# Scores in two-part fp32r on half-height row tiles, with quad 0's rows projected and quad 1's selected, in place of three-part bf16 rows stacked by transfers

## The chip, the cores and the metric

One Trainium2 chip, 8 NeuronCores. Each core runs the same program on one of the 8 sequences; nothing passes between cores. The metric is the device time in microseconds of the slowest core.

## What is computed

The input is x of 8 x 512 x 256 in f32. For one sequence the reference, cut to what matters:

```python
q, k, v = heads(x @ Wq.T), heads(x @ Wk.T), heads(x @ Wv.T)     # 16 heads of 16
s = einsum('htd,hsd->hts', q, k) / 4
e = exp(s - max(s, axis=-1))
att = (einsum('hts,hsd->htd', e, v) / (sum(e, -1) + 1e-8)) @ Wo.T + bo
x = layernorm(x + att)
h = silu(x @ wg.T / 127) * (x @ wu.T / 127)                     # 768 hidden
x = layernorm(x + h @ wd.T / 127)
```

Wq and Wk are scaled by 8, so scores are large and need more than one bf16 part, and the row maxima have to be taken out before the exp.

## The kernel before, in words

A quad is four heads, a unit is one quad by one half (256) of the queries; there are 8 units. A tile of maxima is one head by 128 queries by all 512 keys: 8 tiles for each unit.

**Projections (L612 to L623).** q and k are projected for heads 0 to 7 and 8 to 15 (`m` 0 and 1) with fp32r matmuls; weights and x are each split into a high and a low fp32r part, so a bank takes 6 matmuls of 512 columns. ACT writes the first bf16 part of each bank (L420), DVE the rest, the second and the third (L485 to L506), POOL those of `m` 1 (L352 to L359). `Q_TERMS` and `K_TERMS` say which part of q meets which part of k; six pairs of 16 rows give K of 96 (`KQ`), and three rows more for the maximum give 99 (`KM`).

**Stacks.** The parts have 8 heads side by side on the partitions; a score wants the six parts of one head below each other. `stack` (L295) moves them by DMA into `qk`: 13 transfers on SP (`SP_STACKS`), 4 on POOL (`POOL_STACKS`). PE waits for all of `m` 0 before the first maximum and for all of `m` 1 before unit 2 (L640 to L643).

**Order.** `build_order` (L97) writes one list of events, and each engine walks through its own part of it; engines work in order and wait on semaphores. In step s stand two tiles of maxima (`rowmax`, PE L646, DVE L515, a ring of three PSUM banks `rm_ps`) and, 8 steps later (`LAG`), two score tiles of 2 heads (`score`, PE L682, two banks `sc_ps`; exp on ACT L437). Every second step has the products with v of two key tiles (`product`, L697; four heads side by side in column tiles of 32). `keep_warm` (L654) is a matmul on zeros.

**The maxima's way.** When a unit's 8 tiles are done POOL splits the maxima into three bf16 parts (`split_max`, L377 to L382); PE turns them (`turn_max`, L662) two tiles into the next unit, DVE copies the turned rows (L522), SP sends them into the last three rows of q in `qk` (L331), and the unit's first score waits for that (`mrow_in`, L674). Keys have ones in these rows (L324).

**The end.** `BETWEEN` places the turning of outputs, division, output projection and first layernorm of half 0 among the steps; `TAIL` is the order of the rest: half 1's attention end, both halves' feed-forward, the second layernorm.

## Time and profile before

| | |
|---|---|
| time of 3 runs | 123.4 us median (123.09 to 123.93) |
| the profiled execution | 123.51 us; its span on the slowest core 121.7 us |
| spans of the eight cores | 119.7 to 121.7 us |
| busy in the span | PE 97.2, PE's weight loads 58.6, DVE 76.1, ACT 55.4, POOL 34.3 us |

The profile is one execution on its slowest core (core 3). The span runs from the first instruction to the last; the time has 1.8 us more around it. The chain of waits is followed back from the last instruction, at each step to what released it. PE is TensorE's matmuls, PEld its weight loads, SPq the sequencer of SyncE that issues transfers. The page's share of busy time is a mean over stages with other limits, so the stages are read one by one.

### The profile page before, as it was taken

What the parts mean: (1) busy time and instruction counts of PE and PEld (TensorE: products, weight loads), DVE (VectorE), ACT (ScalarE), POOL (GpSimd) and SP (SyncE); (2) the same over time, 40 slices, a digit from 0 to 9 for tenths busy, and PEclk for the clock granted to TensorE, in tenths of its full rate; (3) what the DMA queues carried; (4) which work ended last, traced back from release to release, by engine and by line L of the source; (5) the groups of instructions that cost most, each with busy time, mean ns of one, the idle gap of its engine ahead of it and who ended that gap; (6) DMA issues with size and microseconds to landing.
All of it is one profiled execution on the core that took longest, in us unless ns stands there. A gap on an engine that the chain in (4) does not pass through costs nothing.

```text
span 121.7 us, 1995 instructions; the slowest of 8 cores (119.7 to 121.7 us)
## 1 busy us (share of the span) xinstructions
PE 97.2 (80%) x737; PEld 58.6 (48%) x737; DVE 76.1 (63%) x151; ACT 55.4 (46%) x105; POOL 34.3 (28%) x75
## 2 busy tenths in 40 slices
PE   6599960009982699999999999999888999899910
PEld 2276840003220343454445444557454799799900
DVE  5555910007996274788877779793631498876672
ACT  4245350000000363767878676685898353355200
POOL 5002599000043300514222130502300006265840
PEclk9999998555999657999999999999999999999995
DMA  2886999999996310050505033060000000000004
GB/s 89 251 152 259 145 120 130 123 109 121 111 111 65 84 51 2 0 130 4 125 12 130 6 71 66 3 128 0 7 0 0 0 5 0 0 0 5 0 2 170
DMA packets 7412, 8.48 MB, mean 70 GB/s; under 512 B 603, under 2 KB 6251, under 8 KB 7403
## 3 DMA queue, kind: packets, MB, share of 16 engines
q1 hardware_dynamic: 4555, 5.47, 28.0%
q0 software_dynamic: 2848, 2.88, 12.5%
q8 instruction: 6, 0.10, 0.4%
q14 instruction: 3, 0.02, 0.1%
HBM read 4.59 MB, written 0.52 MB: 42 GB/s over the span
## 4 chain that ended last, share of the span: by engine, by line
PE 55%; DMA 20%; DVE 10%; ACT 5%; SPq 3%; issue 2%; POOL 1%; POOLq 1%; DVEq 0%; ACTq 0%
PE pv_ps L697 14%; PE sc_ps L682 13%; DMA qk<-parts 10%; PE rm_ps L646 10%; DMA wqk_in<-wqk 5%; DMA qk<-mrows 4%; DVE negmax L515 4%; ACT e L437 3%; PE fi_ps L767 3%; PE rm_ps L784 2%; PE rm_ps L767 2%; PE sc_ps L767 2%; SPq L305 1%; PE sc_ps L735 1%; PE fi_ps L735 1%
## 5 line engine op out<-in xcount | busy, mean ns | idle before, releaser
L515 DVE TENSOR_REDUCE negmax<-rm_ps 128x1 f32<-128x512 f32 x64 | 40.9, 684 | 23.8 <-PE rm_ps L646 23.8
L437 ACT ACTIVATE e<-sc_ps 128x512 f32<-128x512 f32 x60 | 33.6, 598 | 35.2 <-PE sc_ps L682 33.5
L646 PE MATMUL rm_ps<-qk 96*128 96x512 bf16 x64 | 26.9, 420 | 10.1 <-DMA qk<-parts 10.1
L682 PE MATMUL sc_ps<-qk 99*128 99x256 bf16 x120 | 23.9, 288 | 4.8 <-DMA qk<-mrows 3.3
L682 PEld LDWEIGHTS sc_ps<-qk 99*128 99x128 bf16 x120 | 9.2, 100 | 18.2 <-ACT e L437 8.2
L697 PE MATMUL pv_ps<-e,v 128*32 128x256 f32 x256 | 17.9, 396 | 0.0
L377 POOL TENSOR_TENSOR mparts<-negmax,zeros 128x8 bf16<-128x8 f32 x8 | 1.5, 193 | 48.6 <-DVE negmax L515 48.6
L646 PEld LDWEIGHTS rm_ps<-qk 96*128 96x128 bf16 x64 | 6.7, 105 | 15.6 <-issue 11.7
L697 PEld LDWEIGHTS pv_ps<-e,v 128*32 128x32 f32 x256 | 6.8, 112 | 8.2 <-issue 5.0
L402 POOL TENSOR_TENSOR hl<-hf,hh 128x512 fp32r<-128x512 f32 x6 | 7.8, 1294 | 4.7 <-ACT hh L409 4.6
L654 PE MATMUL fi_ps<-zeros 128*128 128x512 bf16 x18 | 7.6, 430 | 0.0
L396 POOL TENSOR_TENSOR veps<-mv,eps_ln 128x2 f32<-128x2 f32 x4 | 0.9, 216 | 18.1 <-DVE mv L585 18.0
L305 POOL DMA_DIRECT2D qk<-parts x4 | 2.3, 580 | 9.8 <-ACT parts L409 8.5
L409 ACT ACTIVATE hh<-hf 128x512 fp32r<-128x512 f32 x6 | 3.8, 630 | 2.7 <-DVE hf L562 2.7
L409 ACT ACTIVATE oT<-pv_ps 128x256 f32<-128x256 f32 x8 | 3.1, 383 | 3.6 <-PE pv_ps L697 3.5
L602 PE MATMUL rm_ps<-zeros 128*128 128x512 bf16 x7 | 3.2, 630 | 1.2 <-DVE zeros L468 1.2
L409 ACT ACTIVATE wqkh<-wqk_in 128x256 fp32r<-128x256 f32 (+1 forms) x3 | 1.4, 483 | 4.9 <-DMA wqk_in<-wqk 4.9
L621 PE MATMUL fi_ps<-xh,wqkh 128*128 128x512 f32 x4 | 2.5, 633 | 1.3 <-ACT wqkh L409 1.3
L522 DVE COPY mrows<-rm_ps 16x256 bf16<-16x256 bf16 x8 | 2.2, 270 | 2.1 <-PE rm_ps L662 2.1
L593 DVE TENSOR_SCALAR x<-res,mv,rstd 128x256 f32<-128x256 f32 x4 | 2.4, 645 | 1.6 <-POOL rstd L398 1.6
L482 DVE TENSOR_TENSOR wqkl<-wqk_in,wqkh 128x256 fp32r<-128x256 f32 (+1 forms) x3 | 1.5, 512 | 2.7 <-ACT wqkh L409 2.7
L581 DVE BATCH_NORM_STATS2 stats<-res 128x6 f32<-128x256 f32 x8 | 3.0, 410 | 0.0
(161 smaller groups left out, 168.9 us busy)
## 6 DMA issues: line engine op xcount, KB each, us to landing
qk<-parts SPq DMA_DIRECT2D x7, 256.0 KB, 16.2
qk<-parts SPq DMA_DIRECT2D x6, 128.0 KB, 8.2
wgT<-wg POOLq DMA_DIRECT2D x2, 384.0 KB, 4.1
wuT<-wu POOLq DMA_DIRECT2D x2, 384.0 KB, 3.7
wdT<-wd POOLq DMA_DIRECT2D x2, 384.0 KB, 4.1
x_in<-xT SPq DMA_DIRECT2D x2, 256.0 KB, 3.4
wvo_in<-wvo SPq DMA_DIRECT2D x2, 256.0 KB, 5.7
xb<-x_tok SPq DMA_DIRECT2D x1, 512.0 KB, 7.7
```

The source lines that it names most:

```text
L305: eng.dma_start(qk[DH * row:DH * (row + 1), HM * m:HM * (m + 1), operands, :], parts[:, m, at[0]:at[-1] + 1:max(at[-1] - at[0], 1), :]).th ...
L402: nc.gpsimd.tensor_tensor(h_tiles(hl, half, k), ffn_slot(hf, half, k), h_tiles(hh, half, k).bitcast(F32), ALU.subtract).then_inc(hl_done, 1)
L409: return nc.scalar.activation(dst, src, ACT.Copy)
L437: nc.scalar.activation(flat(e[:, a % RING, 2 * b:2 * b + 2, :]), score_bank(2 * a + b)[0], ACT.Exp, scale=DH ** -0.5).then_inc(exp_done, 1)
L515: nc.vector.tensor_reduce(negmax[:, u % 2, i // 4, i % 4:i % 4 + 1], rm_ps[:, n % RM_BANKS, :], AX.X, ALU.max, negate=True).then_inc(rm_fr ...
L581: last = nc.vector.bn_stats(stats[:, n, t, :], res[:, half, t, :])
L602: mm(rm_ps[:, 0, :], zeros[:, 0:P], zeros[:, :], start=True, stop=True)
L646: mm(rm_ps[:, n % RM_BANKS, :], qs[0:KQ, h, t * P:(t + 1) * P], ks[0:KQ, h, :], start=True, stop=True).then_inc(rm_full, 1)
L654: mm(fi_ps[:, 0, :], zeros[:, 0:P], zeros[:, :], start=True, stop=True)
L682: last = mm(bank[:, j * TH:(j + 1) * TH], ks[0:KM, h, kt * P:(kt + 1) * P], qs[0:KM, h, TH * half:TH * (half + 1)], start=True, stop=True)
L697: last = mm(pv_ps[VC * j:VC * (j + 1), 0:TH], v1[:, kt, 4 * quad + j, :], e[:, a % RING, j, :], start=(kt == 0), stop=(kt == TT - 1), tile ...
L767: last = mm(ffn_banks(half, k)[which][:, i * TH:(i + 1) * TH], (wgT, wuT)[which][:, c, g * P:(g + 1) * P], part[:, half, c, :], start=(q = ...
```

## The change

Scores and maxima take q and k in two fp32r parts (high, low): three blocks of 16 rows (high by high, high by low, low by high) make K of 48, with the maximum's rows 51. Two heads stand in `qk` at rows 0 and 64 (`rows_of`, a group each), so `qk` has 8 slots. The heads come there in three ways:

- quad 0: the weights are copied four times side by side (`own_h`, `own_l`), so the projection gives the blocks in place; ACT copies the high part, and DVE writes high or low by a column of 0 and -1 (`low_rows`);
- quad 1: projected once, split (the low part is made on PE by a matmul with minus the identity, `low`), then selected into place by matmuls with 0/1 matrices (`select`, `choice`), and copied by ACT;
- quads 2 and 3: projected and split between the maxima, then stacked by 24 transfers.

`AFTER` says what stands on PE behind each of the first 16 maxima. Unit 1 is now quad 0's second half (`UNIT_ORDER`). In a step the maximum stands ahead of the score, and their heads lie in different groups. The maxima's rows go by two transfers for each unit, one for each group. x's first half is loaded from ACT's queue; wo, x by token and the bias are loaded behind unit 2's row. The ones are sent by ACT. `wvol` is made on POOL. `th`, `hf` and `y` lie in `wqk_in`, `wvo_in` and `x_in`. `BETWEEN` has half 0's end 0 to 4 steps later (output projection after step 33, before 31).

The diff, cut to its core (order, layout, stacks):

```diff
-Q_TERMS = (0, 0, 0, 1, 2, 1)
-K_TERMS = (2, 1, 0, 0, 0, 1)
-KQ = DH * len(Q_TERMS)
+
+
+GROUPS = 2
+SLOTS = H // GROUPS
+ROWS = 64
+KQ = 3 * DH
+KM = KQ + 3
 MR = 16
-KM = KQ + 3
+Q_LOW, K_LOW = 2, 0
...
-W_CUTS = ((0, slice(0, 1)), (0, slice(1, 2)), (1, slice(0, 2)))
-
-Q_ONLY, K_ONLY, BOTH = slice(0, 1), slice(1, 2), slice(0, 2)
-SP_STACKS = (((0, Q_ONLY), (1, Q_ONLY), (3, Q_ONLY), (4, BOTH), (3, K_ONLY), (1, K_ONLY), (0, K_ONLY)),
-             ((2, BOTH), (3, BOTH), (4, BOTH), (1, BOTH), (5, BOTH), (0, BOTH)))
-POOL_STACKS = ((2, Q_ONLY), (5, Q_ONLY), (2, K_ONLY), (5, K_ONLY))
...
+HIGH_BLOCKS, LOW_BLOCKS = (slice(0, 2), slice(1, 3)), (slice(Q_LOW, Q_LOW + 1), slice(K_LOW, K_LOW + 1))
+HIGH_STACKS = [(block, which, group) for block, which in ((0, 0), (1, 0), (1, 1), (2, 1)) for group in range(GROUPS)]
+LOW_STACKS = [(block, which, group) for block, which in ((Q_LOW, 0), (K_LOW, 1)) for group in range(GROUPS)]
+UNIT_ORDER = ((0, 0), (1, 0), (0, 1), (0, 2), (0, 3), (1, 1), (1, 2), (1, 3))
 FFN_LOADS = 6
...
+AFTER = {
+    0: [("project", 2, 0)],
+    1: [("low", 1)],
+    2: [("project", 2, 1)],
+    3: [("select", 0)],
+    4: [("select", 1)],
+    5: [("low", 2), ("select", 2)],
+    6: [("project", 3, 0)],
+    7: [("select", 3)],
+    8: [("project", 3, 1)],
+    9: [("low", 3), ("values", 0)],
+    10: [("keep_warm", 1)],
+    11: [("values", 1)],
+    12: [("keep_warm", 1)],
+    13: [("values", 2)],
+    14: [("keep_warm", 1)],
+    15: [("values", 3)],
+}
...
-        if s == 0:
-            order.append(("keep_warm", 2))
         for b in range(2):
-            if 0 <= a < RM_STEPS:
-                order.append(("score", a, b))
             if s < RM_STEPS:
                 n = 2 * s + b
                 order.append(("rowmax", n))
-                if a < 0:
-                    order.append(("keep_warm", 1))
+                order += AFTER.get(n, [])
...
+            if 0 <= a < RM_STEPS:
+                order.append(("score", a, b))
...
-        parts = sb("parts", [P, MT, 2 * 3, T], BF16)
-        rest = sb("rest", [P, 2, T], F32)
-        qk = sb("qk", [KM, H, 2, T], BF16)
+        parts = sb("parts", [P, QUADS - 1, 2, T], F32R)
+
+        high = parts[:, 1:3, :, :].rearrange("p n r t -> p (n r) t")
+        qk = sb("qk", [P, SLOTS, 2, T], F32R)
...
-        mrows = sb("mrows", [MR, 2, TH], BF16)
+        mrows = sb("mrows", [MR, 2, TH], F32R)
...
             u, i = divmod(n, TILES_U)
             half, quad = unit(u)
-            return u, 4 * quad + i % 4, HT * half + i // 4, i
-
-        def part_of(k, n):
-
-            return parts[:, k // 2, 3 * (k % 2) + n, :]
+            group, g, t = 1 - i % 2, i // 2 % 2, i // 4
+            return u, group, 2 * quad + g, HT * half + t, t, 2 * group + g
+
+        def rows_of(group, n):
+            return slice(ROWS * group, ROWS * group + n)
+
...
+
+            return k // 2, 1 - k % 2, (sc_ps, fi_ps)[k // 2][:, k % 2, :]
+
+        def four_times(w, c):
+
+            return w[:, c, :].rearrange("p (h d) -> p h d", d=DH).unsqueeze(2).broadcast_to([P, 2 * 4, 4, DH])
+
+        def by_head(w, c):
+            return w[:, c].rearrange("p k n -> p (k n)").rearrange("p (h r d) -> p h r d", r=4, d=DH)
+
+        def own_columns(w, c, slot, which):
+            return w[:, c, 2 * which + slot, :]
...
-        def stack(eng, m, row, operands, done):
-
-            chosen = range(2)[operands]
-            for which in chosen:
-                part = (Q_TERMS, K_TERMS)[which][row]
-                if part == 0:
-                    eng.wait_ge(p1_done, 2 * m + which + 1)
-                else:
-                    eng.wait_ge((p2_done, p3_done)[part - 1][m], which + 1)
-            at = [3 * which + (Q_TERMS, K_TERMS)[which][row] for which in chosen]
-            eng.dma_start(qk[DH * row:DH * (row + 1), HM * m:HM * (m + 1), operands, :],
-                          parts[:, m, at[0]:at[-1] + 1:max(at[-1] - at[0], 1), :]).then_inc(done, 16)
+        def stack(eng, done, n, block, which, group):
+            low = block == (Q_LOW, K_LOW)[which]
+            eng.wait_ge(pl_done if low else ph_done, n)
+            first = ROWS * which + 2 * DH * group
+            eng.dma_start(qk[ROWS * group + DH * block:ROWS * group + DH * (block + 1), 2 * n:2 * n + 2, which, :].bitcast(F32),
+                          parts[first:first + 2 * DH, n - 1, 1 if low else 0, :].bitcast(F32)).then_inc(done, 16)
...
+            sp.dma_start(wqk_in[:, 0], wqk[:, 0]).then_inc(wqk_landed[0], 16)
+            sp.dma_start(x_in[:, 1, :], xT[:, 1, :]).then_inc(x_landed[1], 16)
+            sp.dma_start(wqk_in[:, 1], wqk[:, 1]).then_inc(wqk_landed[1], 16)
+            sp.dma_start(wqk_in[:, 2:4], wqk[:, 2:4]).then_inc(wqk_landed[2], 16)
...
+            for move in HIGH_STACKS:
+                stack(sp, stacked[0], 2, *move)
             for u in range(UNITS):
                 half, quad = unit(u)
                 sp.wait_ge(rm_free, RM_AT["turn_max", u] + 1)
-                sp.dma_start(qs[KQ:KM, 4 * quad:4 * quad + 4, TH * half:TH * (half + 1)],
-                             mrows[0:12, u % 2, :]).then_inc(mrow_in[u], 16)
+                if u == 0:
+                    sp.wait_ge(rows_done, 4)
+                for group in range(GROUPS):
+                    first = ROWS * group + KQ
+                    sp.dma_start(qs[first:first + 3, 2 * quad:2 * quad + 2, TH * half:TH * (half + 1)].bitcast(F32),
+                                 mrows[6 * group:6 * group + 6, u % 2, :].bitcast(F32)).then_inc(mrow_in[u], 16)
+                if u == 0:
+                    for move in LOW_STACKS:
+                        stack(sp, stacked[0], 2, *move)
+                elif u == 1:
+                    for move in LOW_STACKS:
+                        stack(sp, stacked[1], 3, *move)
+                elif u == 2:
+                    sp.dma_start(wvo_in[:, 1], wvo[:, 1]).then_inc(wo_landed, 16)
+                    sp.dma_start(xb[:, :, :], x_tok).then_inc(tok_landed, 16)
+                    sp.dma_start(bo_rows[:, :], bo.broadcast_to([P, D])).then_inc(bo_landed, 16)
...
+                    nc.gpsimd.tensor_tensor(part[2], rest, part[1], ALU.subtract).then_inc(m_split, 1)
+                    if u == 0:
+                        for move in HIGH_STACKS:
+                            stack(pool, pool_stacked, 3, *move)
```

POOL's preparation, then ACT's and DVE's start and PE's first products:

```diff
+            pool.wait_ge(zero_done, 1)
+            pool.wait_ge(id_done, 2)
+            nc.gpsimd.tensor_tensor(minus_ident[:, :], zeros[:, 0:P], ident[:, :], ALU.subtract).then_inc(minus_done, 1)
+            nc.gpsimd.memset(choice[:, :, :, :, :].bitcast(F32), 0.0).then_inc(blank_done, 1)
+            pool.wait_ge(blank_done, 1)
+            rows_of_part = ident[:, :].rearrange("p (w g d s) -> p w s g d", w=2, g=GROUPS, s=2)
...
+                for s in range(2):
+                    for part, blocks in enumerate((HIGH_BLOCKS[which], LOW_BLOCKS[which])):
+                        for b in range(blocks.start, blocks.stop):
+                            nc.gpsimd.tensor_tensor(by_block(choice[:, which, s, part, :])[:, :, b, :],
+                                                    rows_of_part[:, which, s],
+                                                    zeros[:, 0:GROUPS * DH].rearrange("p (g d) -> p g d", g=GROUPS),
+                                                    ALU.add).then_inc(choice_done, 1)
+            pool.wait_ge(wqkh_done, 2)
+            nc.gpsimd.tensor_tensor(wqkl[:, 2:4], wqk_in[:, 2:4], wqkh[:, 2:4].bitcast(F32), ALU.subtract).then_inc(wqkl_pool_done, 1)
+            pool.wait_ge(wvoh_done, 1)
+            nc.gpsimd.tensor_tensor(wvol[:, 0], wvo_in[:, 0], wvoh[:, 0].bitcast(F32), ALU.subtract).then_inc(wvol_done, 1)
```

```diff
+            act.dma_start(x_in[:, 0, :], xT[:, 0, :]).then_inc(x_landed[0], 16)
+            act.wait_ge(wqk_landed[0], 16)
+            for c in range(CT):
+                copy(by_head(own_h, c),
+                     four_times(wqk_in[:, 0], c)).then_inc(own_h_done, 1)
+            act.wait_ge(x_landed[1], 16)
+            copy(xh[:, 1, :], x_in[:, 1, :]).then_inc(xh_done[1], 1)
+            act.wait_ge(wqk_landed[1], 16)
+            copy(wqkh[:, 1], wqk_in[:, 1]).then_inc(wqkh_done, 1)
+            for k in range(4):
+                act.wait_ge(rows_full, k + 1)
+                copy(high[:, k, :], own_rows(k)[2]).then_inc(high_done, 1)
+                if k == 1:
+                    act.wait_ge(wqk_landed[2], 16)
+                    copy(wqkh[:, 2:4], wqk_in[:, 2:4]).then_inc(wqkh_done, 1)
+            act.wait_ge(part_full, 1)
+            copy(parts[:, 0, 0, :], part_bank(1)).then_inc(ph_done, 1)
+            act.wait_ge(wv_landed, 16)
+            copy(wvoh[:, 0], wvo_in[:, 0]).then_inc(wvoh_done, 1)
 
             for event in ORDER:
-                if event[0] == "score":
...
+                if event[0] == "project" and event[2] == CT - 1:
+                    n = event[1]
+                    act.wait_ge(part_full, n)
+                    if n == 2:
+                        act.wait_ge(rows_done, 4)
+                    copy(parts[:, n - 1, 0, :], part_bank(n)).then_inc(ph_done, 1)
+                elif event[0] == "low":
+                    n = event[1]
+                    act.wait_ge(low_full, n)
+                    copy(parts[:, n - 1, 1, :], part_bank(n)).then_inc(pl_done, 1)
+                elif event[0] == "select":
+                    k = event[1]
+                    slot, which, bank = chosen_rows(k)
+                    act.wait_ge(chosen_full, k + 1)
+                    copy(qk[:, slot, which, :], bank).then_inc(chosen_done, 1)
+                    if k == 3:
+                        act.wait_ge(ones_done, 1)
+                        act.wait_ge(rows_done, 4)
+                        act.wait_ge(chosen_done, 4)
+                        for group in range(GROUPS):
+                            first = ROWS * group + KQ
+                            act.dma_start(ks[first:first + 3, :, :].bitcast(F32), ones[:, :].bitcast(F32).unsqueeze(1).broadcast_to([3, SLOTS, T]))\
...
+            for k in range(4):
+                slot, which, bank = own_rows(k)
+                dve.wait_ge(high_done, k + 1)
+                nc.vector.scalar_tensor_tensor(qk[:, slot, which, :], high[:, k, :].bitcast(F32), low_rows[:, which:which + 1],
+                                               bank, ALU.mult, ALU.add).then_inc(rows_done, 1)
 
...
+            terms = [(own_h, xh), (own_h, xl), (own_l, xh)]
+            for c in range(CT):
+                for k in range(4):
+                    slot, which, bank = own_rows(k)
                     for n, (w, x) in enumerate(terms):
                         if k == 0:
                             pe.wait_ge(xh_done[c], 1) if x is xh else pe.wait_ge(xl_done, c + 1)
-                        pe.wait_ge(wqkh_done if w is wqkh else wqkl_done, cut + 1)
-                        last = mm((fi_ps, sc_ps)[m][:, which, :], w[:, m, which, c, :], x[:, c, :],
-                                  start=(c == 0 and n == 0), stop=(c == CT - 1 and n == len(terms) - 1))
-                last.then_inc(qk_full, 1)
-
-            pe.wait_ge(wvol_done, 1)
-            pe.wait_ge(r_done, 2)
```

What the change moves, as rows of the programs. First PE from the first maximum on; before, with matmuls on zeros between:

```order
L654 MATMUL fi_ps<-zeros 128x512 x2
L646 MATMUL rm_ps<-qk 128x512
L654 MATMUL fi_ps<-zeros 128x512
L646 MATMUL rm_ps<-qk 128x512
L654 MATMUL fi_ps<-zeros 128x512
L646 MATMUL rm_ps<-qk 128x512
```

And now (L733 is a projection, L752 the low part, L764 a selection, L797 a maximum):

```order
L797 MATMUL rm_ps<-qk 128x512
L733 MATMUL sc_ps<-xh,wqkh 128x512
L733 MATMUL sc_ps<-xl,wqkh 128x512
L733 MATMUL sc_ps<-xh,wqkl 128x512
L797 MATMUL rm_ps<-qk 128x512
L752 MATMUL pv_ps<-parts,minus_ident 128x512
L797 MATMUL rm_ps<-qk 128x512
L733 MATMUL sc_ps<-xh,wqkh 128x512
L733 MATMUL sc_ps<-xl,wqkh 128x512
L733 MATMUL sc_ps<-xh,wqkl 128x512
L797 MATMUL rm_ps<-qk 128x512
L764 MATMUL fi_ps<-parts,choice 128x512 x2
```

The projections of later quads and the selections have moved from ahead of the maxima, or come anew, to stand between them. Second, PE from one group of products to the next; before:

```order
L697 MATMUL pv_ps<-e,v 32x256 x8
L682 MATMUL sc_ps<-qk 128x256 x2
L646 MATMUL rm_ps<-qk 128x512
L682 MATMUL sc_ps<-qk 128x256 x2
L646 MATMUL rm_ps<-qk 128x512
L682 MATMUL sc_ps<-qk 128x256 x2
L646 MATMUL rm_ps<-qk 128x512
L682 MATMUL sc_ps<-qk 128x256 x2
L646 MATMUL rm_ps<-qk 128x512
L697 MATMUL pv_ps<-e,v 32x256 x8
```

And now:

```order
L846 MATMUL pv_ps<-e,v 32x256 x8
L797 MATMUL rm_ps<-qk 128x512
L831 MATMUL sc_ps<-qk 128x256 x2
L797 MATMUL rm_ps<-qk 128x512
L831 MATMUL sc_ps<-qk 128x256 x2
L797 MATMUL rm_ps<-qk 128x512
L831 MATMUL sc_ps<-qk 128x256 x2
L797 MATMUL rm_ps<-qk 128x512
L831 MATMUL sc_ps<-qk 128x256 x2
L846 MATMUL pv_ps<-e,v 32x256 x8
```

Each maximum has gone from behind its score pair to ahead of it. Third, SP's queue behind the loads; before:

```order
L305 DMA qk<-parts 16x8x512 x3
L305 DMA qk<-parts 16x8x1024
L305 DMA qk<-parts 16x8x512 x3
L305 DMA qk<-parts 16x16x512 x2
L305 DMA qk<-parts 16x8x1024
L305 DMA qk<-parts 16x16x512 x3
L331 DMA qk<-mrows 3x4x256 x8
```

And now:

```order
L361 DMA qk<-parts 16x2x512 x8
L383 DMA qk<-mrows 3x2x256 x2
L361 DMA qk<-parts 16x2x512 x4
L383 DMA qk<-mrows 3x2x256 x2
L361 DMA qk<-parts 16x2x512 x4
L383 DMA qk<-mrows 3x2x256 x2
L392 DMA wvo_in<-wvo 128x512
```

The first maxima rows have moved from behind all stacks to between them, and are two transfers each.

## Rows read from the trace of the kernel before

**Rows 1.** The chain of waits in order of time: start us, us, what

```profile
14.67 12.36 DMA qk<-parts
...
30.34 4.88 DVE negmax L515 x8
...
35.44 5.03 DMA qk<-mrows
...
40.59 0.59 PE sc_ps L682 x2
```

**Rows 2.** Windows: stretch, busy PE PEld DVE ACT POOL, granted clock, DMA share, GB/s

```profile
27.00:30.30 3.30, 3.14 (x8) 1.19 (x9) 2.08 (x3) 0.00 (x0) 0.00 (x0) 0.50 1.11 120
...
40.50:48.00 7.50, 7.41 (x38) 3.21 (x39) 4.34 (x7) 3.58 (x6) 0.26 (x1) 0.54 0.24 55
...
61.20:67.80 6.60, 6.42 (x62) 3.10 (x61) 5.20 (x9) 4.81 (x9) 1.42 (x5) 1.00 0.27 63
```

**Rows 3.** The chain of waits later on, at three starts, and eight fp32r matmuls

```profile
48.96 0.38 PE sc_ps L682 x2
...
75.31 0.38 PE sc_ps L682 x2
...
95.45 1.11 PE fi_ps L767 x8
...
107.65 0.94 PE fi_ps L767 x8
```

**Rows 4.** Timeline, 55 to 65 us: start us, us, engine, line, operation, idle before

```profile
55.52 0.13 PEld L682 LDWEIGHTS sc_ps<-qk 99*128 99x128 bf16 x2 [0.54 <-issue]
...
58.06 0.28 PE L662 MATMUL rm_ps<-identb,mparts 128*16 128x128 bf16 x2
...
59.07 0.70 SPq L331 DMA_DIRECT2D qk<-mrows  x1
...
59.91 1.07 PE L697 MATMUL pv_ps<-e,v 128*32 128x256 f32 x16
...
61.40 2.30 ACT L437 ACTIVATE e<-sc_ps 128x512 f32<-128x512 f32 x4 [0.90 <-PE sc_ps L682]
...
62.11 0.13 PEld L682 LDWEIGHTS sc_ps<-qk 99*128 99x128 bf16 x2 [0.54 <-DMA qk<-mrows]
62.14 0.38 PE L682 MATMUL sc_ps<-qk 99*128 99x256 bf16 x2 [0.18 <-ACT e L437]
...
62.80 0.38 PE L646 MATMUL rm_ps<-qk 96*128 96x512 bf16 x1
...
63.11 1.07 PE L697 MATMUL pv_ps<-e,v 128*32 128x256 f32 x16
...
64.65 0.28 PE L662 MATMUL rm_ps<-identb,mparts 128*16 128x128 bf16 x2
```

**Rows 5.** Timeline of the first loads and projections

```profile
3.48 0.43 DVE L473 CAST xh<-x_in 128x512 fp32r<-128x512 f32 x1 [0.87 <-DMA x_in<-xT]
...
5.09 0.42 ACT L409 ACTIVATE wqkh<-wqk_in 128x256 fp32r<-128x256 f32 x1 [3.07 <-DMA wqk_in<-wqk]
...
5.84 0.63 ACT L409 ACTIVATE xh<-x_in 128x512 fp32r<-128x512 f32 x1 [0.34 <-DMA x_in<-xT]
...
6.21 0.63 PE L621 MATMUL fi_ps<-xl,wqkh 128*128 128x512 f32 x1
...
6.64 0.63 PE L621 MATMUL fi_ps<-xh,wqkl 128*128 128x512 f32 x1
```

**Rows 6.** Groups by form (busy us, mean ns), and issues of qk's transfers (ns min/median/max)

```profile
L409 ACT ACTIVATE parts<-sc_ps 128x512 bf16<-128x512 f32 x2 | 1.2, 597 | 1.8 <-PE sc_ps L621 1.8
...
L490 DVE TENSOR_TENSOR rest<-sc_ps,parts 128x512 f32<-128x512 f32 x2 | 1.3, 682 | 0.0
```

```profile
L305 SPq DMA_DIRECT2D qk<-parts x13: 547/587/1175, 10.8 to 20.2; - x13
L331 SPq DMA_DIRECT2D qk<-mrows x8: 697/698/757, 35.4 to 85.5; - x8
```

313 lines of the change are left out of this document (174 added, 139 removed).

## Prediction

> **What bounds the kernel now.** I read four views: the chain of waits in order of time, the windows, the timeline of one pair of steps in the middle, and the durations by form. The reader is to see three stretches.
>
> The start: after the projections the chain is one transfer piece, 14.67 to 27.03, of 12.36 us: the last stacks of bf16 parts [rows 1]. Only then do maxima run. Eight of them take 4.88 us on DVE, 0.61 each, and the first maxima row has to travel, 35.44 to 40.46, before the first score at 40.59 [rows 1]. TensorE was idle before both, and the granted clock shows it: 0.50 in 27.0 to 30.3 and 0.54 in 40.5 to 48.0, the lower level, 1.2 GHz [rows 2].
>
> The middle: six units (4 heads by 256 queries) with scores beside later maxima. In 61.2 to 67.8 PE is busy 6.42 of 6.60 us, DVE 5.20, ACT 4.81, clock 1.00 [rows 2]. Unit starts on the chain are 40.59, 48.96 and, four units on, 75.31 [rows 1, 3]: 8.37 us for the first (cold clock) and 6.59 for each later one. One pair of steps goes 59.91 to 63.11, 3.20 us: four-head products 1.00; 0.49 to the first exp at 61.40; the exp 0.60; 0.14 to the score at 62.14; two score pairs, two maxima and the turn to the next products, 0.97 [rows 4]. So PE and ACT bound it in turns.
>
> The end: from 75.31 to the end of the last product near 95.45 (20.14), and 26.25 from there to the span's end at 121.7 [rows 3].
>
> **The change, part by part.**
>
> *Start, up to the first maximum.* Removed: 17 stack transfers, the casts and rests of the three bf16 parts, and the wait for them ahead of the first maximum. Added: quad 0's rows come straight out of a projection with the weights copied four times (24 matmuls of 512 columns), and one ACT pass and one DVE pass for each of four banks. The first load lands at 3.48, the second at 5.09, the x of the other half at 5.84 [rows 5]; now the weights go first on SP and x on ACT's queue beside them. With an ACT copy of 0.63 the first product can stand near 4.6, the low weights at 5.6. Then 22 more own matmuls and 6 of quad 1. They start 0.43 apart at the lower level (6.21 to 6.64) [rows 5]; at the upper one 512 columns take 0.23, by 0.94 for eight of 256 [rows 3]. The windows would call that early stretch full clock, so for it I go by the spacing. I let the clock rise near 7, since PE now works almost without a gap from 1.2: 4 cold and 24 warm make 5.6 + 1.7 + 5.5 = 12.8 for the end, 11.4 for the last own bank. Bounds: 12.0 if warm at once, 14.0 if ten run cold, as far as 9.9. ACT passes take 0.60 and DVE passes over 512 columns 0.68 [rows 6]; one of each, and one cast of weights that ACT has in between, behind the last own bank give the first maximum at 13.3 on DVE.
>
> *Between the maxima.* DVE alone would need 11 x 0.61 = 6.7 us up to the turn of unit 0's row. But PE works in order, and AFTER puts a projection, a low part or a selection ahead of each next maximum, and these wait for ACT: ten passes of 0.60 and the two issues of the ones (priced as the 0.70 of SP's row transfers [rows 6]) from 12.85 make 7.4, plus some 1.5 of waiting for PE to fill a bank: the third high part is out at 21.7. Its low matmul, the first values (0.75) and one maximum put the turn at 23.3; queued behind that low matmul are values, maximum 10 and the turn, and the scores of unit 0 wait for them. I add 0.5 for changes of tile shape (below): 23.8. From the turn to SP's issue it is 1.01 (58.06 to 59.07), the issue 0.70 [rows 4], and now there are two such transfers, one for each row group. Landing from the start of the second: 2.5 in a quiet stretch, 5.03 as the first one now [rows 1]; POOL's eight stacks of 64 KB run beside it, so I take 3.5. First score: 23.8 + 1.0 + 0.7 + 3.5 + 0.1 = 29.1. Bounds 27.5 and 33. Before 40.59: 11.5 us gained. No gap of many us stands ahead of it, so the clock should be up: the first unit takes no 8.37.
>
> *Stacks of quads 2 and 3.* 24 transfers of 64 KB by their shapes, 1.5 MB where the 17 had 3. They are issued from about 15.7, 0.59 each [rows 6]; the last low ones of quad 2 near 28, and unit 3's maxima want them near 35. Cost nothing, hidden by units 1 and 2; if they take the 12.36 us of the piece above, they cost up to 4. Quad 1 needs none: eight selection matmuls, counted above. The late loads of wvo, x and bias lie behind unit 2's row on SP; their users come a unit later, 0 to 1 us.
>
> *The middle.* Scores and maxima have K of 51 at rows 0 or 64 in place of 99 and 96. In one tile form after the other nothing changes: 0.234 in place of 0.216 a pair, some 0.04 more in a pair of steps. If a maximum in one row group streams beside the score pair in the other, the path of a pair of steps loses one maximum of 0.22, the one between the last score and the products (at 62.80, with the products at 63.11) [rows 4]: 3.20 becomes 3.0, a unit 6.2. Only that one counts, since the others lie beside the exps.
>
> What is late next is the maxima row. Turn to first score is 4.08 us (58.06 to 62.14). PE's weight load there saw that transfer as its last releaser and had been idle for 0.54, since 61.57 [rows 4]; so it landed 2.5 to 3.0 after its issue at 59.07. Two transfers add 0.70: 1.01 + 0.70 + 2.5 = 4.2 from the turn. A unit has 2.29 us from its first score to the next turn (62.14 to 64.65, less the 0.22), so it can't be shorter than 2.29 + 4.2 = 6.5. I take 6.45, bounds 6.15 (row hidden) and 7.05 (3.04 to land). Five intervals: 32.3, for 34.7 before, 1.8 of which was the cold clock.
>
> *The end.* Same work, the output projection two steps later. 20.0 for 20.14, bounds 19.2 and 21.5; the tail's list is the same, 26.25. Buffers th, hf and y lie in spent inputs: nothing.
>
> **A rule against the change.** The row first: from the maximum at 62.80 to the products at 63.11 it is 0.31, though 512 columns take 0.22: 0.09 for going from the full array to four column tiles [rows 4]. The Trainium skill, TensorEngine Tiling (Array Packing), Key Properties, says that a change of the tiling mode drains TensorE. By the row, 16 maxima of half height among full-height matmuls bring up to 32 changes, 2.9 us, of which I count 0.5 as the rest lies in waits for ACT. By the rule read strictly all 2.9 would count, and the sum would be 2.4 us higher. The skill's TensorE: Matmul & The Clock Gate, Part 3, has tiles of different row groups run side by side; by that the pair of steps loses 0.22, by no row here, as no row shows row tiles.
>
> **The sum**, against the profiled execution: 29.1 + 32.3 + 20.0 + 26.25 = 107.65 of span. That execution took 123.51 with a span of 121.7, 1.8 around it, and lies 0.1 from the median of 123.4. So 109.4 less that 0.1: 109.3.
>
> **Rivals.**
> *Row transfer hidden, groups side by side*: the unit is 6.15, five save 1.5, and the first score comes at 28: 106.7. For it: at 55.52 the weight load shows no transfer as its releaser [rows 4]. Against: at 62.11 it does, with one transfer.
> *No side by side*: row tiles stream one after the other. A pair of steps stays 3.24, a unit is 6.7, and 109.3 + 5 x 0.25 = 110.6. This is also the case that the tiles don't do what they say. No row speaks for or against it, so it keeps a third of the forecast's chance.
> *A late start*: ten products run cold (1.2), all drains count (2.4), the row lands in 5.0 (1.5) or a stack holds unit 3: 2 to 5 us, 113.
> *Slower than before*: matmuls of fp32r in a half-height tile stream at the four-pass rate of the fp32 products. Then a maximum is 0.88 and a score pair 0.88; even two side by side make a unit of 7.0 + 2.0 + 0.4 = 9.4, eight units 20 us more, and 17 maxima of the start some 7: 136. It turns slower than 123.4 once a unit reaches 8.2 (14.1 over eight units) with all else as forecast. Against: eight fp32r matmuls of 256 columns at full height take 0.94 [rows 3], one pass.
>
> **How the numbers follow.** Forecast 0.45; hidden row 0.15; no side by side 0.15; late start 0.19; slower 0.04; the rest, 0.02, near no change. The forecast's own bounds are 106 to 112; the range of 8 in 10 takes in the hidden row and most of a late start: 104.8 to 114.5. Under 1% can't be told from no change here. All cases but the last two are faster by over 1%: 0.94; within 1% 0.02; slower 0.04.
>
> **What would show it.** First maximum on DVE at 13 to 15; first score at 28 to 31 behind the row transfer; clock 1.00 in the first unit; units 6.2 to 6.7 apart with the row transfer as last releaser; a maximum and a score pair starting within some 0.05 us of each other. Wrong: a first score after 33, units over 7.1, or maxima of unit 3 waiting for stacks.

## The result, and the profile after

| | before | after |
|---|---|---|
| device time, median (range) | 123.44 us (123.09 to 123.93) | 139.86 us (135.97 to 141.82) |
| profiled execution | 123.51 us | 135.97 us |
| its span, slowest core (all cores) | 121.7 us (119.7 to 121.7) | 133.8 us (124.7 to 133.8) |
| granted clock in it, by core | 0.90 to 0.92 | 0.86 to 0.92 |

The ratio of after to before is 1.109, with an interval of 1.094 to 1.124. Medians here and below are over all executions, while ratios leave out the slow ones (those with one die's cores behind the other's, or over 1.5% above the fastest: here two of four, so the ratio is 1.109 and not 1.133 as the medians would give). The forecast was 109.3 us, in a range of 104.8 to 114.5: wrong in sign, by 30 us. What follows is read on core 6, the slowest, where nothing else is said.

First the page of the profile after: the clock in 40 slices of 3.3 us, and the group of the maxima (busy us, mean ns | idle before).

```profile
PEclk9999999995555589999655555799999999999998
...
L797 PE MATMUL rm_ps<-qk 48*128 48x512 f32 x64 | 33.1, 567 | 0.0
```

The reader is to see two stretches of low clock, of five slices and more each: 30.7 to 47.7 and 64.8 to 85.3. The mean of a maximum, 567 ns, mixes those at either clock; with the clock up one adds 0.24 us to the chain below (48.72), so 512 columns do stream in one pass.

The chain of waits (start us, us, what):

```profile
0.76 5.25 DMA x_in<-xT
...
6.51 3.47 PE sc_ps L720 x6
...
15.63 0.42 PE rm_ps L797
16.05 0.91 PE sc_ps L733 x3
...
25.77 1.35 ACTq L530
27.16 0.73 ACTq L530
...
30.55 0.21 PE rm_ps L811 x2
30.76 0.72 PE rm_ps L797
...
40.69 0.42 PE sc_ps L831 x2
...
48.72 0.24 PE rm_ps L797
...
59.42 5.11 DMA qk<-mrows
```

Four things stand there. The first product is at 6.51 (forecast 4.6), behind the half of x that ACT's queue loads. The turn of unit 0's maxima is at 30.55 (forecast 23.8), behind two issues of ones on ACT, 1.35 and 0.73 us. From 30.76 on a maximum is 0.72 in place of 0.42: the clock has fallen. So the first score stands on the chain at 40.69 (it starts at 40.11, beside a maximum), where it stood before the change, at 40.59 [rows 1], and not at 29.1.

The windows (us, busy PE, PEld, DVE, ACT, POOL, granted clock, DMA share, GB/s):

```profile
24.60:28.60 4.00, 2.20 (x8) 0.86 (x6) 1.88 (x3) 1.20 (x2) 0.78 (x4) 1.00 0.21 44
...
32.00:36.00 4.00, 4.00 (x13) 2.47 (x13) 1.59 (x3) 0.60 (x1) 1.04 (x3) 0.50 0.52 121
...
44.00:48.00 4.00, 4.00 (x28) 2.27 (x27) 1.86 (x4) 1.59 (x4) 0.00 (x0) 0.53 0.25 56
57.60:64.60 7.00, 4.17 (x38) 2.40 (x37) 4.69 (x8) 3.67 (x7) 1.64 (x5) 1.00 0.81 94
66.00:70.00 4.00, 4.00 (x26) 1.75 (x18) 1.66 (x4) 1.42 (x4) 0.29 (x1) 0.50 0.43 98
```

Each fall comes behind a stretch with gaps (2.20 busy of 4.00; 4.17 of 7.00, the wait for the row of maxima from 59.42). What is new is what follows: TensorE counts as busy 3.97 us and more of every 4.00, and the clock stays at its lower level, 1.2 GHz, until near 48, and again until 85. Before the change the same kind of fall, at 27.0 to 30.3 and 40.5, was over in 3 to 7.5 us of work [rows 2]. Busy does not mean streaming here. Between 31 and 40 half-height maxima take turns with full-height matmuls, and each change of form takes time in which no columns stream (sized below), which the trace counts as busy.

### The profile page after: what moved, and what is told of

Its sections match the earlier page's. It is cut to its first block, busy times and chain, and to the rows that moved or that the text cites. A ratio compares the mean times of both kernels' runs of the same rounds, so it can differ in the third digit from the quotient of the medians.

```text
span 133.8 us, 2072 instructions; the slowest of 8 cores (124.7 to 133.8 us)
## 1 busy us (share of the span) xinstructions
PE 117.4 (88%) x752; PEld 75.1 (56%) x752; DVE 75.9 (57%) x151; ACT 61.0 (46%) x116; POOL 38.2 (29%) x91
## 4 chain that ended last, share of the span: by engine, by line
PE 76%; DMA 8%; DVE 6%; ACT 4%; issue 2%; ACTq 2%; POOL 1%; POOLq 1%; DVEq 0%; SPq 0%
PE rm_ps L797 16%; PE pv_ps L846 14%; PE sc_ps L831 11%; DMA x_in<-xT 4%; DMA qk<-mrows 4%; PE sc_ps L720 4%; PE fi_ps L916 3%; PE fi_ps L708 2%; ACT e L546 2%; PE fi_ps L720 2%; PE rm_ps L933 2%; PE sc_ps L733 2%; PE fi_ps L764 2%; PE pv_ps L708 2%; ACTq L530 2%
## 5 line engine op out<-in xcount | busy, mean ns | idle before, releaser
L797 PE MATMUL rm_ps<-qk 48*128 48x512 f32 x64 | 33.1, 567 | 0.0
L831 PE MATMUL sc_ps<-qk 51*128 51x256 f32 x120 | 27.0, 380 | 3.5 <-DMA qk<-mrows 2.7
L831 PEld LDWEIGHTS sc_ps<-qk 51*128 51x128 f32 x120 | 17.8, 231 | 9.0 <-DMA qk<-mrows 3.7
L797 PEld LDWEIGHTS rm_ps<-qk 48*128 48x128 f32 x64 | 15.5, 241 | 13.1 <-issue 8.4
L846 PE MATMUL pv_ps<-e,v 128*32 128x256 f32 x256 | 21.6, 463 | 0.3 <-ACT e L546 0.3
L479 POOL TENSOR_TENSOR hl<-wvo_in,hh 128x512 fp32r<-128x512 f32 x6 | 7.8, 1294 | 4.7 <-ACT hh L486 4.6
L486 ACT ACTIVATE parts<-sc_ps 128x512 fp32r<-128x512 f32 x6 | 3.6, 598 | 8.5 <-PE sc_ps L720 4.6
L486 ACT ACTIVATE hh<-wvo_in 128x512 fp32r<-128x512 f32 x6 | 3.8, 630 | 2.7 <-DVE wvo_in L662 2.7
L622 DVE CAST mrows<-rm_ps 16x256 fp32r<-16x256 bf16 x8 | 3.2, 403 | 1.5 <-PE rm_ps L811 1.5
L486 ACT ACTIVATE qk<-fi_ps 128x512 fp32r<-128x512 f32 x4 | 2.4, 596 | 2.8 <-PE fi_ps L764 2.8
```

The costliest lines, as they stand in the source:

```text
L479: nc.gpsimd.tensor_tensor(h_tiles(hl, half, k), ffn_slot(hf, half, k), h_tiles(hh, half, k).bitcast(F32), ALU.subtract).then_inc(hl_done, 1)
L486: return nc.scalar.activation(dst, src, ACT.Copy)
L797: mm(rm_ps[:, n % RM_BANKS, :], qs[rows_of(group, KQ), slot, t * P:(t + 1) * P], ks[rows_of(group, KQ), slot, :], start=True, stop=True).t ...
L831: last = mm(bank[:, j * TH:(j + 1) * TH], ks[rows_of(b, KM), slot, kt * P:(kt + 1) * P], qs[rows_of(b, KM), slot, TH * half:TH * (half + 1 ...
L846: last = mm(pv_ps[VC * j:VC * (j + 1), 0:TH], v1[:, kt, 4 * quad + j, :], e[:, a % RING, j, :], start=(kt == 0), stop=(kt == TT - 1), tile ...
```

## The experiments

Times are medians with their range; the kernel before, run beside each group, took 123.4 to 124.1 us. Where an interval is given, it is that of the ratio to the kernel before. "Unit" is the time from one copy of oT to the next on a core whose clock is up: 6.59 before [rows 3], 7.00 after.

### Was it a gap, or the loads?

*e1: the two transfers of ones issued by SyncE, behind the stacks of quad 2's high parts, not by ACT.*

```diff
+            for group in range(GROUPS):
+                first = ROWS * group + KQ
+                sp.dma_start(ks[first:first + 3, :, :].bitcast(F32), ones[:, :].bitcast(F32).unsqueeze(1).broadcast_to([3, SLOTS, T]))\
+                    .then_inc(ones_in, 16)
...
-                            act.dma_start(ks[first:first + 3, :, :].bitcast(F32), ones[:, :].bitcast(F32).unsqueeze(1).broadcast_to([3, SLOTS, T]))\
-                                .then_inc(ones_in, 16)
```

> The changed kernel with the two transfers of the ones issued from SP (behind the high stacks of quad 2) and no longer from ACT, where they held the copy of quad 3's high part for 2.1 us. Theory G (the clock falls because TensorE stands still from 24.6 to 28.6, waiting for that copy): the stop shrinks to about 2 us, the clock stays at 2.4 GHz from 28.6 on, and the median falls from 139.9 by 8 to 10 us, to about 130. Rival R (the half-height fp32r tiles themselves let the clock fall, whatever the stop): the clock falls all the same by about 32 us, and only 1 to 2 us are gained, from the earlier start.

Measured: 137.88 us (125.41 to 138.79). The first exponential of a core moved from 40.5 to 44.2 down to 32.0 to 35.6, and the gap before the turn was gone. But on six cores the clock fell all the same, between 34.7 and 39.3, and on a seventh at 58. Core 2, of 135.2 us:

```profile
32.00:36.00 4.00, 3.96 (x23) 2.65 (x22) 2.60 (x5) 0.89 (x2) 0.86 (x5) 1.00 0.43 103
36.00:40.00 4.00, 3.53 (x29) 2.02 (x29) 3.54 (x7) 2.85 (x6) 0.59 (x1) 0.91 0.40 101
40.00:44.00 4.00, 4.00 (x28) 2.65 (x28) 2.58 (x4) 2.17 (x4) 1.43 (x5) 0.50 0.29 66
```

TensorE is busy 7.5 of the 8 us in whose last part the clock falls. The theory that ACT's gap cost the clock falls; the issues cost what they delay, not more. One core kept its clock, and shows what this kernel is worth with it:

```profile
core 1: 115.7 us, clock 0.995
core 2: 135.2 us, clock 0.772
```

The changed kernel itself shows it too: in its execution of 137.9 us cores 5 and 3 kept clocks of 0.990 and 0.989 and had spans of 118.3 and 118.9.

*e2: the loads of the output weights, x and the bias at the head of SyncE's queue, not behind unit 2's row.*

```diff
+            sp.dma_start(wvo_in[:, 1], wvo[:, 1]).then_inc(wo_landed, 16)
+            sp.dma_start(xb[:, :, :], x_tok).then_inc(tok_landed, 16)
...
-                elif u == 2:
-                    sp.dma_start(wvo_in[:, 1], wvo[:, 1]).then_inc(wo_landed, 16)
```

> The changed kernel with the loads of wo, x by token and the bias issued at the start behind wv, as before, and no longer behind unit 2's row of maxima. Theory L (unit 3's row waits 3 to 7 us behind these 0.9 MB, and the stop drops the clock on some cores for another 20 us): units 2 to 5 lie about 6.6 to 7 us apart on every core, the spread of the cores' spans falls from 9 us to under 4, and the median falls by 6 to 9 us to about 132. Rival: the row's landing is late for another reason, and the wait of 3 to 5 us ahead of unit 3's scores stays; then within 2 us of 139.9.

Measured: 141.2 us (133.27 to 142.22), and the clock fell at 25.8 to 30.3 on all eight cores. The loads are not the cause of the first fall. But units 2 to 5 did come to 7.0 to 7.2 us wherever the clock was up, and no core fell a second time in this execution, as three had (3, 6 and 7) with the loads behind unit 2's row.

### Was it the height of the tiles, or their changes of form?

*e3: the same instructions over the full height (112 and 115 rows, both row groups at once).* The scores are then sums over two heads; the exponential's scale is smaller, so that it stays finite, and the ones go to spare space.

```diff
-                       ks[rows_of(group, KQ), slot, :], start=True, stop=True).then_inc(rm_full, 1)
+                       ks[0:ROWS + KQ, slot, :], start=True, stop=True).then_inc(rm_full, 1)
...
-                                  qs[rows_of(b, KM), slot, TH * half:TH * (half + 1)], start=True, stop=True)
+                                  qs[0:ROWS + KM, slot, TH * half:TH * (half + 1)], start=True, stop=True)
```

> The changed kernel with maxima and scores over the rows of both groups at once: 112 and 115 rows in place of 48 and 51, full-height tiles. So each tile computes the sum of two heads' scores (and of what lies between the groups); the exp's scale is made small; the ones go to a spare buffer. As many matmuls of as many columns. Theory R: with tall matmuls the clock comes back within 3 to 8 us after a stop, as in the kernel before, and 2.4 GHz holds from about 36 on; no change of tile form ahead of and behind each maximum saves some 0.2 us each, and the median is 125 to 129. Rival G: the stop from 24.6 to 28.6 alone sets the clock; it stays at 1.2 GHz to 45 or beyond as now, and the time stays within 3 us of 139.9.

Measured: 121.18 us (120.65 to 123.3), ratio 0.979 (0.969 to 0.989); clocks 0.96 to 0.99 on all eight cores, against 0.86 to 0.92. The same columns, order and transfers, and 18.7 us less. Its page and its chain at the first maxima:

```profile
PEclk9999999985599999999999999999999999999998
```

```profile
16.66 0.23 PE rm_ps L800
16.89 0.70 PE sc_ps L736 x3
```

The clock falls here too, on three cores, but is back after 7 us at most. And a maximum with the projection piece behind it takes 0.93, where the half-height one takes 0.42 + 0.91 = 1.33 (15.63 and 16.05 after): 0.4 us for the way to the other tile form and back, 0.2 each way. So e3 takes away two things at once, the low rows and the changes of form around each maximum, and can't tell them apart.

Its warm unit is 7.27 us, longer than the 7.00 of the half-height tiles: with their changes of form paid they save 0.27. Three steps of its chain on core 1, whose clock is up, are needed further down:

```profile
46.22 1.00 PE pv_ps L849 x16
...
48.38 0.61 ACT e L549
...
50.03 1.00 PE pv_ps L849 x16
```

*e4: the kernel before with short tiles: bf16 over 48 rows for the maxima and 35 for the scores.* The remaining rows of each product are left out.

```diff
-                    mm(rm_ps[:, n % RM_BANKS, :], qs[0:KQ, h, t * P:(t + 1) * P], ks[0:KQ, h, :],
+                    mm(rm_ps[:, n % RM_BANKS, :], qs[0:48, h, t * P:(t + 1) * P], ks[0:48, h, :],
...
-                                  qs[0:KM, h, TH * half:TH * (half + 1)], start=True, stop=True)
+                                  qs[64:KM, h, TH * half:TH * (half + 1)], start=True, stop=True)
```

> The kernel before, its maxima over the first 48 of the 96 rows and its scores over the last 35 of the 99 (half-height tiles at rows 0 and 64, bf16): it leaves three of six products of parts out of the maxima and four out of the scores; the exp's scale is made small. Nothing else differs, so the starts and waits are those of before. Theory R: the clock, which came back at 47.9 in the kernel before, stays at 1.2 GHz much longer behind the wait for the first row, to 55 or beyond, and the time rises by 4 us or more, to 128 or more. Rival G: the clock comes back where it did, and the time is 123.4 or less, less by up to 0.4 us for each unit if groups stream side by side (121).

Measured: 129.12 us (128.28 to 134.08), ratio 1.039 (1.029 to 1.050), clocks 0.82 to 0.84 for 0.90 to 0.92. Windows on core 5:

```profile
28.00:34.00 6.00, 6.00 (x12) 1.14 (x11) 4.06 (x6) 0.00 (x0) 0.00 (x0) 0.50 1.10 112
...
58.00:64.00 6.00, 5.59 (x46) 1.84 (x44) 3.53 (x6) 2.95 (x6) 1.96 (x6) 0.50 0.01 3
```

With 96 rows the clock was up again after the first 3 us of this work:

```profile
30.00:33.00 3.00, 3.00 (x13) 1.03 (x12) 2.84 (x6) 0.00 (x0) 0.00 (x0) 0.94 1.09 116
```

With 48 rows it stays at 0.50 from 20 us (where it fell before too, in the wait for the stacks) to 64 on this core, and for 34 us and more on all eight; before the change it was back at 30. Neither the type nor the change's start is in this kernel, so short rows in it are enough to hold the clock down. Whether the rows do it by themselves this run can't say, for the edit brought changes of form too. Up to 45 us the short maxima take turns with the full-height matmuls on zeros that stood there before (chain, core 5):

```profile
28.47 0.54 PE rm_ps L646
29.00 0.54 PE fi_ps L654
```

Each takes 0.54, where it took 0.43 at the same clock before (29.03 and 29.45); so a change of form costs 0.11 here, with bf16 weights. Where the clock is up, units are 5.9 us here, shorter than the 6.59 of before, so short tiles do gain by standing side by side; this kernel has one row transfer a unit and its scores ahead of its maxima.

*e5 and e6: only the maxima at full height (e5), or only the scores (e6).* Of e3's diff, e5 has the first change and e6 the second:

```diff
 e5:
+                       ks[0:ROWS + KQ, slot, :], start=True, stop=True).then_inc(rm_full, 1)
 e6:
+                                  qs[0:ROWS + KM, slot, TH * half:TH * (half + 1)], start=True, stop=True)
```

> As e3_tall, but only the maxima over the 112 rows of both groups; the scores keep their half-height tiles of 51 rows. It computes sums of two heads in the maxima, and the scores without the rows of ones. Theory R in its simple form (the clock goes by how much of the array's height the matmuls use): with 64 tall matmuls of 512 columns the clock holds most of the time; 122 to 130, between e3 (121.2) and the changed kernel (139.9). Rival D (the changes between tile forms ahead of and behind each maximum cost the time, and the clock is a by-product of the gaps that they make): there are now two changes of form for each score pair, 128 in the middle, so the time is as bad as 139.9 or worse and the clock low.

> As e3_tall, but only the scores over the 115 rows of both groups; the maxima keep their half-height tiles of 48 rows. Sums of two heads in the scores. Theory R: as e5, 122 to 130, since scores have as many columns in all as the maxima; at the start nothing changes, so the first score comes at 32 to 37 on cores whose clock holds. Rival D: changes of form everywhere, 139.9 or more.

Measured: e5 171.32 us (170.5 to 172.8), ratio 1.392 (1.379 to 1.404); e6 182.27 (182.13 to 182.4), ratio 1.479 (1.474 to 1.484). Both are far slower than the kernel with short tiles alone, with clocks near 0.71 and 0.68. That is a miss for theory R, and it ends its simple form, by which each full-height matmul helps. Rival D had put it on record: as bad as 139.9 or worse, and the clock low. The chain of e5:

```profile
59.95 0.72 PE sc_ps L834 x2
60.67 0.72 PE rm_ps L800
61.40 0.72 PE sc_ps L834 x2
```

512 columns take 0.43 at this clock (after the change, 0.42 at 65.20 and 69.24, a maximum among short scores); here each step takes 0.72. So a change of form into an fp32r matmul costs 0.29 at 1.2 GHz, at every instruction, and the page shows the clock low in 23 of the 40 slices. At the lower clock a unit takes 15.94 us in e5, and 10.47 where all these tiles are short (e1, core 2). Those 5.5 us more, in five units, are 27 of the 34 us between the spans of e5's slowest core and that one (169.2 and 135.2). So most of what the mix costs is not a still lower clock but the changes' own time and the loss of side by side: a unit of full-height tiles alone takes 12.20 at this clock (e7 below, core 7).

*e7: full-height form, but 66 rows.* Against e3:

```diff
-                       ks[0:ROWS + KQ, slot, :], start=True, stop=True).then_inc(rm_full, 1)
+                       ks[0:ROWS + 2, slot, :], start=True, stop=True).then_inc(rm_full, 1)
...
-                                  qs[0:ROWS + KM, slot, TH * half:TH * (half + 1)], start=True, stop=True)
+                                  qs[0:ROWS + 2, slot, TH * half:TH * (half + 1)], start=True, stop=True)
```

> As e3_tall, but maxima and scores over rows 0 to 65 alone: the form of the tiles is the full height, as in e3, but 66 rows carry data in place of 112 and 115. Heads of the second group aren't computed, and each score takes in two rows of the other head. If the clock goes by the tile's form (which row groups are switched on), the time is that of e3, 121 +- 1. If it goes by the rows that carry data, it lies between e3 and the changed kernel, 126 to 140, with the clock at 1.2 GHz for long stretches on most cores. In both cases no change of tile form stands beside the maxima.

Measured: 148.1 us (147.43 to 149.65), above what either side expected. In the profiled execution seven cores had spans of 115.4 to 119.9 and clocks of 0.93 to 0.99; core 7 had 145.3 and 0.736. On the seven the clock did not fall after the first 13 us, or came back in 3 to 10 us; on the eighth it stayed low from 34 to 110 us. The time is the slowest core's, and one is enough. Core 7, on which TensorE has no gap in 40 us:

```profile
60.00:80.00 20.00, 20.00 (x106) 12.55 (x105) 8.95 (x14) 8.40 (x15) 5.55 (x13) 0.50 0.09 22
80.00:100.00 20.00, 20.00 (x97) 13.24 (x97) 10.68 (x18) 7.93 (x15) 2.22 (x6) 0.50 0.20 39
```

This is the comparison that tells rows from forms. Forms, columns and order are those of e3, and only the rows in use differ. In each of five executions one to three cores had mean clocks of 0.72 to 0.82; in e3's four executions no core was under 0.95. So fewer rows alone can keep the clock low. They don't on every core, which the half-height tiles nearly do, so the changes of form, or the still smaller height, count beside them; no run has half-height tiles without changes of form.

### Can the clock be held?

*e8: e1, with one full-height matmul on zeros ahead of every fourth maximum.*

```diff
+                    if event[1] >= 16 and event[1] % 4 == 0:
+                        for _ in range(1):
+                            mm(rm_ps[:, n % RM_BANKS, :], zeros[:, 0:P], zeros[:, :], start=True, stop=True)
```

> e1_ones_on_sp with one full-height matmul on zeros (128 rows, 512 columns) ahead of every fourth maximum from the 17th on, into the bank that the maximum then overwrites; right behind the products, where TensorE changes its tile form anyway. All else and the result stay. Theory R: the added height keeps the clock up on more cores: median under e1's 137.9, down to 122 to 128 if the dose is enough; its own price is 12 x 0.22 = 2.7 us at most. Rival (zeros carry no weight, or the clock falls for another reason): 137.9 to 141.

Measured: 125.85 us (125.53 to 132.23), ratio 1.019 (1.015 to 1.024): 12 us off e1's median, by adding work. Spans are 115.6 to 123.6. One of e1's four executions took 125.41, so what changed is how often and how long a core loses its clock: seven cores had lost it in e1's profiled execution, here three do, for 14 us at most. Whether the height of these matmuls does it, or only that there are more of them, is open: matmuls on zeros at half height were not run.

*e9: e8 with the loads early, by the diff of e2:*

```diff
+            sp.dma_start(wvo_in[:, 1], wvo[:, 1]).then_inc(wo_landed, 16)
```

> e8_zeros_one (125.9) with the loads of wo, x by token and the bias back at the start. With the clock mostly held, what these loads cost by themselves can be seen: if unit 3's row still waits behind them, 1 to 2 us are gained and the cores lie closer (124 to 125); if the 0.9 MB at the start delay the weights and x of the first projections or nothing is gained at unit 3, 125.9 +- 1.

Measured: 123.7 us (121.39 to 127.1), ratio 0.989 (0.984 to 0.994), clocks 0.965 to 0.994, spans 114.6 to 120.7. The edit that did nothing for the time in e2 takes 2 us off once the clock is held. It is the fastest version with the reference's arithmetic, and level with the kernel before: the medians are 123.7 and 123.5, the ratio is 1% under 1, and the executions still differ by 5.7 us.

*e10: e8 with the first 16 maxima in pairs* (so the form changes half as often); *e11: e8 with the zeros, the transposes of oT and the turn of the maxima all behind the products, ahead of the maximum that stands there*; *e12: e11 with pairs and early loads.* The diffs are in the tables AFTER (e10, e12) and BETWEEN and in the place of the turn (e11, e12):

```diff
-    0: [("project", 2, 0)],
-    1: [("low", 1)],
-    2: [("project", 2, 1)],
+    1: [("project", 2, 0), ("low", 1), ("project", 2, 1)],
...
-    21: [("turn_o", 0, 1)],
+    22: [("turn_o", 0, 1)],
...
+                if n >= TILES_U and n % TILES_U == 2:
+                    order.append(("turn_max", n // TILES_U - 1))
                 order.append(("rowmax", n))
...
-                    if event[1] >= 16 and event[1] % 4 == 0:
+                    if event[1] >= 18 and event[1] % 4 == 2:
```

> e8_zeros_one with the first 16 maxima in pairs: two maxima of the two groups back to back, and the full-height products, selections and low parts of both behind the second. Half as many changes of tile form at the start. Theory D (a change of form costs some 0.2 us each way, since a maximum takes 0.42 there and 0.24 in e3): 8 fewer there and back, 3 us earlier to the first score, less what waits for ACT: 123 to 124.5. Rival (the start hangs on ACT's copies, and the changes lie in waits): 125.9 +- 0.7.

> e8_zeros_one with all full-height work of the middle gathered behind the products, where the form changes anyway: the zeros matmul at every fourth maximum from the 19th, the turn of the maxima one tile earlier, the turns of the outputs one step later. Theory D: a unit lost two to four changes of 0.2 us each, so units come down from 7.0 to 6.3 or 6.5, and the row of maxima goes out one tile sooner: 3 to 4 us less, 122 to 123. Rival (units are set by the row's two transfers and ACT's exps): 125.9 +- 1. If the clock falls again since there is less full-height work in all: above 127.

> e9, e10 and e11 together: ones on SP, loads early, zeros matmuls and turns behind the products, first maxima in pairs. If the parts add up: 125.9 less 1, less 2, less 3: 119 to 121, faster than the kernel before (123.4). If the clock is lost on a core, over 124.

Measured: e10 125.93 us (124.11 to 129.64), ratio 1.012 (0.997 to 1.027); e11 126.05 (123.2 to 129.97), ratio 1.003 (0.997 to 1.009); e12 124.95 (124.17 to 125.54), ratio 1.011 (1.007 to 1.016). None met what was expected of it. e10's first exponentials come 2 to 3 us earlier (30.1 to 34.8), and more cores lose the clock (0.845 to 0.978), which takes it back. In e11 and e12 a unit is 7.4 us (7.14 in the one without transposes), not the shorter one hoped for; that is explained below. The parts did not add up to e12's 119 to 121.

### What makes a unit 7.0 us?

On core 1 of e1, whose clock is up, the chain names a transfer:

```profile
57.36 3.00 DMA qk<-mrows
...
60.40 0.61 PE sc_ps L830 x3
```

The second of the row's two transfers, 3.00 us from issue to landing, released the score. That looks like the cause of the 7.0. It had to be moved to be believed.

*e13: e9 with group 1's half of the row issued by GpSimd; e14: the changed kernel with that edit alone.*

```diff
-                for group in range(GROUPS):
-                    first = ROWS * group + KQ
-                    sp.dma_start(qs[first:first + 3, 2 * quad:2 * quad + 2, TH * half:TH * (half + 1)].bitcast(F32),
-                                 mrows[6 * group:6 * group + 6, u % 2, :].bitcast(F32)).then_inc(mrow_in[u], 16)
+                row_of_maxima(sp, u, 0)
...
+                    pool.wait_ge(rm_free, RM_AT["turn_max", u] + 1)
...
+                    row_of_maxima(pool, u, 1)
```

> The run with zeros and early loads (e9, 123.7 us, warm units 7.0 us), with group 1's half of the row of maxima issued by GpSimd instead of by SyncE behind group 0's half. Theory Q (the second of SyncE's two transfers, issued 0.7 us after the first and landed 3.0 after that, sets the unit's period): both halves are issued at once, the row is whole up to 0.7 us earlier, warm units 6.3 to 6.5 us, five or six of them, so 119.5 to 121 us. Theory S (SyncE's place doesn't matter: the units are set by the change of tile form or by the loop of scores and exponentials, or GpSimd's own issue takes as long): units stay within 0.1 of 7.0 and the time within 1 us of 123.7. If GpSimd's transfer lands later than SyncE's second, units above 7.0 and a slower kernel.

> The changed kernel (139.9 us) with only that edit: group 1's half of the row of maxima issued by GpSimd. What the forecast mis-sized in the unit and what it missed of the clock are told apart here: theory Q gives warm units 6.3 to 6.5 instead of 7.0 and leaves the clock low for as long as before, so at most 3 us off the time (136 to 139) and the first score where it was, near 40.6 us. If the row's path were a main cause of the time lost, the kernel would fall to about 130 us or below.

Measured: e13 124.84 us (121.89 to 127.57), ratio 0.991 (0.983 to 0.998); e14 142.08 (132.65 to 142.35). The transfer is gone from the chain of the warm units, and the unit is unchanged: copies of oT start at 66.87, 73.87, 80.87 and 87.86 on core 3 of e14. The theory that the row's second transfer by itself sets the unit falls. Its chain, one unit:

```profile
73.80 0.42 PE rm_ps L806
74.22 0.21 PE rm_ps L820 x2
74.43 0.44 PE sc_ps L841 x4
...
76.60 1.00 PE pv_ps L856 x16
...
78.16 0.61 ACT e L554
...
79.80 1.00 PE pv_ps L856 x16
```

From products to products it is 3.80 (72.80 to 76.60) and 3.20 (76.60 to 79.80). The 3.20 is what it was, with an exponential in it. The 3.80 was 3.39 before (6.59 less 3.20 [rows 3, 4]), with no exponential in it. Either TensorE's stream with its changes of form makes it, or a loop through an exponential that runs beside that stream.

*e15: e9 with the transposes of oT (0.37) right behind the turn, and that pair's zeros ahead of it; e16: the same with the row's half on GpSimd.*

```diff
-    21: [("turn_o", 0, 1)],
...
                     order.append(("turn_max", n // TILES_U - 1))
+                    order += BESIDE.get(s, [])
...
+BESIDE = {13: [("turn_o", 0, 0)], 21: [("turn_o", 0, 1)], 25: [("turn_o", 0, 2)], 29: [("turn_o", 0, 3)]}
```

> The run with zeros and early loads (e9, 123.7 us; warm units 7.0 = a pair of steps of 3.2 with the scores waiting for an exponential, and one of 3.8 that TensorE streams without a gap), with the two full-height transposes of oT moved from between two maxima to right behind the turn of the maxima, and the zeros of that pair of steps moved ahead of the turn: one excursion to the full array in a unit in place of two. The rows of the maxima still both come over SyncE. Theory F (the changes of tile form set the 3.8): TensorE's stream in the pair falls by about 0.35 to 3.45; the row's path then decides, as it lies within some 0.1 us of the same 7.0. So units of 6.7 to 7.0 and 122.5 to 123.7 us. Theory N (forms cost nothing beyond their own columns, 3.8 comes from elsewhere): units and time unchanged.

> The same, and group 1's half of the row issued by GpSimd, which alone moved nothing (e13: units 7.0). If form changes and the row's second transfer are two limits that lie level at 7.0, only both edits together shorten the unit: 6.6 to 6.7 us in the four units that have transposes of oT, 1.2 to 1.6 us off e13, 120.5 to 122.5 us, and a few per cent less at best than the kernel before. If the units stay at 7.0, a third limit holds them (the loop of scores and exponentials would be it).

Measured: e15 135.48 us (128.32 to 140.92), ratio 1.042 (1.032 to 1.052); e16 136.73 (133.67 to 140.07). Units are 7.70 with transposes and 7.33 without, in both, on cores with the clock at 1.00 (e15, core 4: copies of oT at 40.74, 48.43, 55.76, 63.45, 71.15). Neither theory had that. All that came to stand ahead of the first score is added in full: 0.33 of zeros, 0.37 of transposes. The 7.4 of e11 and e12, whose zeros and transposes also went ahead of a pair's first score, is in line with that.

*e17: e13 with the transposes right ahead of that pair's products, and no zeros in that pair; e18: the same with both halves of the row on SyncE.*

```diff
-    21: [("turn_o", 0, 1)],
...
+        order += AHEAD.get(s, [])
         if 0 <= a - PVLAG < RM_STEPS and (a - PVLAG) % 2:
...
+AHEAD = {14: [("turn_o", 0, 0)], 22: [("turn_o", 0, 1)], 26: [("turn_o", 0, 2)], 30: [("turn_o", 0, 3)]}
```

> e13 (123.7 to 124.8 us; row of group 1 by GpSimd; units 7.00 = 3.20 + 3.80) with the two transposes of oT moved from between two maxima to right ahead of the products of that pair of steps, which also use the full height; the one matmul on zeros in that pair goes. The first score stands where it did. Theory F (the 3.80 is TensorE's own stream, and 0.4 of it two changes of tile form around the transposes): the pair takes 3.40 to 3.50 in the units with transposes, so units of 6.6 to 6.7 there on cores with the clock up. Theory W (each pair of steps is set by the loop of scores and exponentials): it stays between 3.7 and 3.8. Less full-height work may cost the clock again, so the time may be anywhere from 121 to 138 us; the units decide, not the time.

> The same with both halves of the row over SyncE again. If F holds in e17 and the second transfer of the row is the next limit just below 7.0: units of 6.8 to 7.0 here, with that transfer as last releaser of the first score. If the row's path has more room: the same units as in e17.

Measured: e17 126.62 us (126.08 to 134.38), ratio 1.020 (1.013 to 1.026); e18 127.69 (125.09 to 130.48). In both kernels units are 7.37 with transposes and 7.00 without. The chain of e17 on core 1:

```profile
62.55 1.00 PE pv_ps L857 x16
...
64.71 0.61 ACT e L552
...
66.35 0.37 PE fi_ps L869 x2
66.72 1.00 PE pv_ps L857 x16
```

The stream is relieved, and an exponential steps into the chain: from 62.55 the pair is again 3.80 to 66.35, and the transposes come on top. So a pair's time is what stands between the products and its first score, then that score, an exponential, and the last scores. Between two maxima, where the change had them, transposes and their changes of form cost nothing: they lay inside the wait for an exponential, and 7.00 is the same with and without them. The first exponential of this pair starts 1.49 us behind its products before the change (63.11 to 64.60), and 2.23 in e14 (72.73 to 74.96), because the maximum and the turn now stand ahead of the score. e15, e16, e17 and e18 agree with that loop. So does e3: it has the change's order, nearly no changes of form, and its pair with the turn takes 3.81, with an exponential in the chain (46.22 to 50.03, 48.38). The direct test, the scores put back ahead of the maxima in the changed kernel, was not run.

## Why the prediction was wrong

**The step that failed.** It read: "No gap of many us stands ahead of it, so the clock should be up: the first unit takes no 8.37." A stretch with gaps did stand there (TensorE 2.20 of 4.00), but e1, without the stop ahead of the turn, still lost the clock on seven cores. The clock was taken as a matter of gaps alone, so the sum had no term for it. The runs show that it also hangs on what the matmuls are: at full height the changed kernel runs at 0.96 to 0.99 and in 121.2 us; the kernel before, given short tiles, loses 0.08 to 0.10 of its clock; and e7 against e3 shows that fewer rows are enough for it, with the forms unchanged. Beside the rows stand the changes of form, whose part in the clock is argued from e5 and e6 and not shown by itself. Of the 133.8 us of span after, some 15 are the clock: cores of the same kernel that kept it had 118.3 and 118.9. The other 11 us over the forecast's 107.65 are in the start, the middle and the end, as follows.

What each term came to with the clock up can be read on core 1 of e1, where the ones are moved: 33.2 to the first score, 34.0 for five units (the first is shorter than the rest), 22.1 for the end and 26.3 for the tail, 115.7 in all, against 29.1 + 32.3 + 20.0 + 26.25.

```profile
33.20 0.61 PE L830 MATMUL sc_ps<-qk 51*128 51x256 f32 x3
...
67.25 0.47 PE sc_ps L830 x2
...
76.22 0.39 ACT oT L493
...
77.82 1.66 PE fi_ps L883 x12
...
88.74 0.64 PE pv_ps L845 x8
```

**Start, 29.1, came out 40.7.** The first product was 1.9 us late: x on ACT's queue lands at 6.0. The first six products took 3.47, and the last of them start 0.43 apart, the lower level, so more than the four counted ran cold. The first maximum on TensorE came at 15.6 in place of about 12.9. The issues of ones were priced at 0.70, as SyncE's row transfers; ACT's took 1.35 and 0.73 and held back the third high part. The turn was 6.8 late. Then the low clock doubled what lay ahead of the first score, so the row's landing was hidden. With the clock up and the ones moved (e1, core 1) the first score is at 33.2, 4.1 us over the forecast and just past its upper bound of 33.

**Changes of tile form.** Counted at 0.5 in all, 2.9 at most, from one row of 0.09. Into an fp32r matmul they are 0.2: about 0.4 a maximum for those of the start, 6.4 us for 16, of which part lies in waits. Into a bf16 matmul they are 0.10 with the clock up (a matmul on zeros behind a maximum takes 0.32 at 30.23, 0.22 without a change) and 0.11 at 1.2 GHz. A weight load takes 0.18 to 0.19 in fp32r (e14, core 3, from 73.73 on) and 0.10 in bf16 (before, 59.05) with the clock up, so what a change costs looks like a weight load that can no longer hide behind the matmul ahead of it; no run tests that. The Trainium skill has the rule (TensorEngine Tiling (Array Packing), Key Properties) that a change of tiling mode drains TensorE. These traces agree, and at twice the price that the prediction took.

**The middle.** 6.45 a unit came out 7.00 (2.8 us in five) where the clock was up, within its bounds of 6.15 to 7.05, for another reason than the one it gave. The forecast took the row transfer for the next limit, landing 2.5 us after its issue. It lands after 3.0, but e13 and e14 took it away and nothing moved. The pair of 3.20 kept its length because the maximum saved stood beside the exponential's wait, and the pair with the turn grew by 0.41 because maximum and turn go ahead of the score. The change's order of instructions showed that, and the sum had no term for it. Taking away one limit at a time (e13, e17) left 7.0, so at least two lay level there, and the profile names only the one that ended last.

**The end.** 20.0 came out 22.1, past its upper bound of 21.5, in e1 (67.25 to 89.38) and in the changed kernel (85.36 to 107.49). The chain has a wait of 1.6 us in it that was not there before: the output projection of half 0 starts at 77.82, behind copies of ACT and DVE from 76.22 on, where it followed a maximum without a gap (82.19 of the kernel before). The prediction took the later place of that projection to cost nothing. Whether its place or the longer units bring the wait was not tested.

**Side by side.** Half-height tiles of different row groups do run beside each other: in the timeline of the changed kernel, core 1, a maximum and the scores behind it start at the same time:

```profile
63.68 0.50 PE L797 MATMUL rm_ps<-qk 48*128 48x512 f32 x1
63.68 0.62 PE L831 MATMUL sc_ps<-qk 51*128 51x256 f32 x3
```

So the rule that the forecast took from the Trainium skill's TensorE: Matmul & The Clock Gate, Part 3, holds, and e4's units of 5.9 show what it can give. In this kernel 0.27 a unit is left of it, the 7.00 against e3's 7.27.

**The slower rival** (136 us, from half-rate matmuls, chance 0.04) named nearly the right time by the wrong mechanism: with the clock up a maximum of 512 columns streams in 0.23 us. What did happen, a clock that stays at its lower level while TensorE counts as busy all the time, was no rival at all.

**What held.** The 24 stacks landed in 2.2 and 2.4 us (medians) and nothing waited for them. The passes of ACT and DVE took 0.60 and 0.68 to 0.74. The tail was 26.3 for 26.25. So one of the four terms of the sum held, three were too small, and the clock had none.

**What stays open.** How rows and changes of form together set the clock, and why rare zeros at full height (e8) help; and why, in e1 and e7, one core keeps its clock and another doesn't with the same program. e15 and e16 lost the clock on some cores again with the zeros only moved. No run here tells a rule that would have given those times ahead.

## What to carry to other kernels

Before cutting a matmul's rows in half on a TensorE-bound kernel, ask what the granted clock does after the next gap: here it came back in 3 to 7 us of work with 96 to 115 rows and stayed low for 17 us and more (30.7 to 47.7 after, 20 to 64 in e4) with 35 to 51 and the changes of form that they brought. Look at every core and several executions, as one core that stays low sets the time. Price each visit to another tile form at 0.4 us there and back in fp32r with the clock up, and ask of every control what else it changes: e3 and e4 moved rows and forms together, and only e7 parted them. When the last releaser is named, look for the limit that lies level behind it before promising what its removal gives, and read from the order what comes to stand ahead of the instruction that feeds the other engine.

## What the runs showed of the hardware that was not expected

- TensorE busy without a gap for 40 us (60 to 100) with maxima and scores of 66 rows, and the granted clock at 0.50 throughout (e7, core 7); seven other cores with the same program were at 0.93 to 0.99, and with 112 and 115 rows all were at 0.96 to 0.99 (e3).
- Adding full-height matmuls on zeros made the median 12 us less (e1 to e8), while making either the maxima or the scores full-height made it 31 to 42 us more (e5, e6 against after).
- A change of tile form into an fp32r matmul: 0.2 us with the clock up, 0.29 at 1.2 GHz; into a bf16 matmul 0.10 and 0.11.
- A DMA issue with a broadcast source on ACT took 1.35 us, the next 0.73; the second transfer of a row of maxima landed 3.0 us after its issue.
